# Attention units on one Trainium2 core: values one unit behind, ahead of the scores, with turned tiles in other PSUM banks

**Trace summary.** The page is one execution under the profiler, slowest core; times in us unless marked ns, Lnnn a source line. Parts: engine busy times, 40 slices in busy tenths (PEclk is TensorE's granted clock), DMA queues, the critical chain, the costliest instruction groups (busy, mean ns, idle before and its releaser), DMA issues.

```text
span 1520.4 us, 42945 instructions
## 1 busy us (share of the span) xinstructions
PE 1397.3 (92%) x13530; PEld 988.7 (65%) x13530; DVE 1145.9 (75%) x2839; ACT 1080.2 (71%) x2411; POOL 925.4 (61%) x1422
## 2 busy tenths in 40 slices
PE   2999999999999999999596999999997999999996
PEld 1666666666666666666364566666665788888885
DVE  2688887888788888888597799999996565666564
ACT  1888888888888888888364456555555777777774
POOL 0266665656565656565787799999993344444443
PEclk9999999999999999999799899999998999999998
DMA  8000000000000000000000000000000000000000
GB/s 244 7 9 5 7 7 5 7 5 7 5 7 5 7 5 7 5 7 4 1 0 0 0 1 0 0 0 0 0 1 2 1 14 14 14 10 10 14 14 21
DMA packets 31928, 18.04 MB, mean 12 GB/s; under 512 B 2704, under 2 KB 30480, under 8 KB 31888
## 3 DMA queue, kind: packets, MB, share of 16 engines
q1 hardware_dynamic: 29008, 14.18, 3.4%
q10 hardware_dynamic: 2880, 3.35, 0.7%
HBM read 13.33 MB, written 4.19 MB: 12 GB/s over the span
## 4 chain that ended last, share of the span: by engine, by line
PE 65%; DVE 18%; issue 5%; POOL 5%; SPq 2%; POOLq 2%; ACT 2%; DVEq 1%; DMA 0%; ACTq 0%
PE bank L641 21%; PE bank L448 8%; PE bank L419 7%; PE bank L407 7%; DVE bank L1233 5%; DVE prod L1224 5%; PE bank L392 4%; PE bank L428 3%; DVE kvl L1214 3%; PE bank L437 3%; PE bank L412 2%; DVE mxT L1066 2%; PE bank L393 2%; PE bank L394 2%; POOL rs L1341 2%
## 5 line engine op out<-in xcount | busy, mean ns | idle before, releaser
L1060 DVE TENSOR_REDUCE m<-bank 128x4 f32<-128x512 f32 x512 | 329.0, 684 | 61.3 <-PE bank L407 52.8
L767 ACT ACTIVATE probs<-bank 128x1024 f32<-128x1024 f32 x256 | 248.2, 1021 | 41.6 <-PE bank L437 38.8
L1370 POOL TENSOR_TENSOR kx<-kT,cst 128x512 fp32r<-128x512 f32 x128 | 133.4, 1042 | 190.3 <-ACT kT L746 178.0
L749 ACT ACTIVATE qx<-bank,bqs,cst 128x128 f32<-128x128 f32 x512 | 194.2, 478 | 0.0
L1472 POOL TENSOR_TENSOR hal<-gated,hah 128x512 fp32r<-128x512 f32 x64 | 82.0, 1292 | 171.9 <-ACT hah L944 171.8
L448 PEld LDWEIGHTS bank<-probs,vz 128*32 128x32 f32 x4096 | 104.0, 109 | 97.5 <-DVE on L1075 52.0
L1436 POOL TENSOR_TENSOR kv<-va,phi 128x1152 f32<-128x1152 f32 x64 | 157.3, 2458 | 8.8 <-DVE phi L1207 8.8
L407 PE MATMUL bank<-kx,qr 32*128 32x512 f32 x512 | 137.4, 496 | 20.9 <-DVE mxT L1066 19.9
L419 PE MATMUL bank<-qx,kT 32*128 32x512 f32 x1024 | 155.1, 617 | 0.0
L953 ACT ACTIVATE hid<-bank,scol 128x512 f32<-128x512 f32 x128 | 88.5, 691 | 86.3 <-PE bank L641 86.1
L448 PE MATMUL bank<-probs,vz 128*32 128x128 f32 x4096 | 138.4, 276 | 1.5 <-DVE on L1075 1.5
(11 more groups left out here) (199 smaller groups left out, 3818.1 us busy)
## 6 DMA issues: line engine op xcount, KB each, us to landing
xTw<-in_xT SPq DMA_DIRECT2D x64, 64.0 KB, 1.8
X<-in_x SPq DMA_DIRECT2D x8, 512.0 KB, 10.2
out_y<-X SPq DMA_DIRECT2D x16, 256.0 KB, 2.3
w<-in_h1T ACTq DMA_DIRECT2D x1, 1024.0 KB, 10.5
w<-in_h2T ACTq DMA_DIRECT2D x1, 1024.0 KB, 13.7
cst<-in_cst SPq DMA_DIRECT2D x1, 392.0 KB, 3.7
w<-in_w3T ACTq DMA_DIRECT2D x1, 256.0 KB, 5.8
w<-in_w1T ACTq DMA_DIRECT2D x1, 256.0 KB, 6.1
```

The source lines that it names most:

```text
L749: last = act.activation(qx[r][:, j, :], PJ[:, 0:P], ACT.Identity, bias=bqs[b][:, j:j + 1], scale=cst[:, C_MQ + j:C_MQ + j + 1])
L767: act.activation(probs[b][:, 2 * half:2 * half + 2].rearrange("p g j q -> p (g j q)"), S[:, half * 1024:(half + 1) * 1024], ACT.Exp).then_ ...
L1060: dve.tensor_reduce(m32[b][:, g, 0:J], M[:, g % 2 * 512:(g % 2 + 1) * 512].rearrange("p (j k) -> p j k", k=P), AX.X, ALU.max, negate=True) ...
L1370: pool.tensor_tensor(kx[r][:], kT[r][:].unsqueeze(1).to_broadcast([P, J, P]), cst[:, C_MK:C_MK + J].unsqueeze(2).to_broadcast([P, J, P]), ...
```

**Old kernel.**

- median of 3 runs: 1521.72 us (1521.66 to 1522.55)
- profiled execution, its time: 1522.57 us
- its span: 1520.4 us
- PE busy: 1397.3 us, 92%
- DVE busy: 1145.9 us, 75%
- ACT busy: 1080.2 us, 71%
- POOL busy: 925.4 us, 61%

**Reference program.**

```python
def _mha(x, W_in, b_in, W_out, b_out, mask):      # 16 heads of 8, windows of 128
    qkv = x @ W_in.T + b_in
    q, k, v = jnp.split(qkv, 3, axis=-1)
    q, k, v = (heads(q), heads(k), heads(v))
    scores = jnp.einsum('bhqd,bhkd->bhqk', q, k) * scale + mask   # mask adds 1 above the diagonal
    a = jax.nn.softmax(scores, axis=-1)
    o = jnp.einsum('bhqk,bhkd->bhqd', a, v).transpose(0, 2, 1, 3).reshape(B, T, D)
    return o @ W_out.T + b_out
...
local_out = _sliding_window_attn(x @ proj_local, Wl_in, bl_in, Wl_out, bl_out, 128)
global_out = _sliding_window_attn(x @ proj_global, Wg_in, bg_in, Wg_out, bg_out, 128)
fused = w[0] * local_out + w[1] * global_out
x = layernorm(x + (fused - mu) * rsqrt(var + eps) * ln_gamma + ln_beta)
```

**Patch.** On TensorE the values go from two units behind to one, and from behind the scores to in front of them; the output projection follows them, and the turns of sums and of results stand ahead of the projections, with the turn of the maxima last. Turned maxima go to the projections' bank, turned results to the values' bank, and the output projection to a bank of the maxima, with the waits that this needs. ScalarE reads the keys and the plain queries, then the values' result of the same unit, then writes the masked queries. VectorE fuses earlier, and reads the turned maxima last.

```diff
-        TR, TO, Y = psum[4][:, 0:P], psum[5][:, 0:P], psum[6][:, 3 * P:4 * P]
+        TR, TO, Y = PJ[:, 3 * P:4 * P], OB[:, 0:P], psum[4][:, 0:P]
...
-            def max_scores(u, r, g):
+            def max_scores(u, r, g, y):
                 if g == 0:
                     pe.wait_ge(q_ready, u + 1)
                     pe.wait_ge(kx_ready, u + 1)
-                    wait(pe, mxT_ready, u)
-                elif g == 1:
-                    wait(pe, onT_ready, u - 4)
-                else:
+                elif g >= 2:
                     pe.wait_ge(m_read, G * u + g - 1)
+                    if g == 2:
+                        wait(pe, y_read, y)
...
             def turn_max(u, b):
                 pe.wait_ge(m_read, G * u + G)
+                wait(pe, mxT_ready, u)
...
             def values(u, b, r):
                 wait(pe, on_ready, u)
+                wait(pe, onT_ready, u - 1)
...
-            def turn_back(u, maxima):
+            def turn_back(u):
                 pe.wait_ge(on_ready, u + 1)
                 wait(pe, onT_ready, u)
-                pe.wait_ge(m_read, G * maxima)
...
-            def out_project(w, i):
+            def out_project(w, i, maxima):
                 pe.wait_ge(onT_ready, 2 * w + 2)
+                pe.wait_ge(m_read, maxima)
                 wait(pe, y_read, w)
...
                     maximum(0)
                     maximum(1)
+                    if there(u - 1, UNITS):
+                        values(u - 1, 1 - b, (r - 1) % RING)
+                    if b == 1 and there(w - 2):
+                        out_project(w - 2, i, G * (u + 1) + 1 if next_one else G * UNITS)
                     if here:
                         scores(u, r)
-                    if there(u - 2, UNITS):
-                        values(u - 2, b, (r - 2) % RING)
                     maximum(2)
                     maximum(3)
                     if here:
                         shift(u, b)
                         mask()
+                    if there(u - 1, UNITS):
+                        turn_sums(u - 1)
+                    if there(u - 2, UNITS):
+                        turn_back(u - 2)
                     if there(u + 3, UNITS):
                         project(u + 3, 1 - b)
                     if next_one:
-                        turn_max(u + 1, 1 - b)
-                    if there(u - 3, UNITS):
-                        turn_back(u - 3, u + 2 if next_one else UNITS)
-                    if b == 1 and there(w - 2):
                         if not there(u + 3, UNITS):
                             pe.wait_ge(v_ready, UNITS)
-                        out_project(w - 2, i)
-                    if there(u - 2, UNITS):
-                        turn_sums(u - 2)
+                        turn_max(u + 1, 1 - b)
...
-            def read_qkv(u, b, r, w):
+            def read_qkv(u, b, r):
                 act.wait_ge(qkv_done, u + 1)
                 wait(act, s_done, G * (u - 3))
-                wait(act, y_read, w)
+                wait(act, mxT_ready, u - 1)
                 act.activation(kT[r][:], ...).then_inc(k_ready, 1)
                 act.activation(qr[r][:], ...)
+            def mask_queries(u, b, r):
                 for j in range(J):
                     last = act.activation(qx[r][:, j, :], ...)
...
                     if there(u + 3, UNITS):
-                        read_qkv(u + 3, 1 - b, (r + 3) % RING, w - 2 + b)
+                        read_qkv(u + 3, 1 - b, (r + 3) % RING)
+                    if there(u, UNITS):
+                        read_sums(u)
+                    if there(u + 3, UNITS):
+                        mask_queries(u + 3, 1 - b, (r + 3) % RING)
                         read_values(u + 3, (r + 3) % RING)
-                    if there(u - 1, UNITS):
-                        read_sums(u - 1)
...
                     if b == 0 and there(w - 3):
                         fused_stats(w - 3)
+                    if b == 1 and there(w - 2):
+                        fuse(w - 2)
...
                         reduce_max(u + 1, 1 - b, 3)
+                    if there(u - 2, UNITS):
+                        copy_back(u - 2, (r - 2) % RING, w - 3 + b)
+                    if there(u - 1, UNITS):
+                        normalise(u - 1)
+                    if next_one:
                         read_max(u + 1, 1 - b)
-                    if there(u - 3, UNITS):
-                        copy_back(u - 3, (r - 3) % RING, w - 3 + b)
-                    if b == 1 and there(w - 2):
-                        fuse(w - 2)
-                    if there(u - 2, UNITS):
-                        normalise(u - 2)
```

More of the change, by code:

```diff
@@ L479, in maximum @@
                         if next_one:
-                            max_scores(u + 1, (r + 1) % RING, g)
+                            max_scores(u + 1, (r + 1) % RING, g, w - 1 if b else w - 2)
                     maximum(0)
                     maximum(1)
+                    if there(u - 1, UNITS):
+                        values(u - 1, 1 - b, (r - 1) % RING)
+                    if b == 1 and there(w - 2):
+                        out_project(w - 2, i, G * (u + 1) + 1 if next_one else G * UNITS)
                     if here:
                         scores(u, r)
-                    if there(u - 2, UNITS):
-                        values(u - 2, b, (r - 2) % RING)
                     maximum(2)
```

**Forecast.** A ring of values, scores and exponentials, ruled by ScalarE in every second unit, was to bound the attention stage: mean 5.38 us a unit, taken as 5.35, so 0.04 x 128 = 5 us less, 1516 us, within 1502 to 1531.

**Outcome.** Run time went down by 1.0%.

| | before | after |
|---|---|---|
| median | 1521.89 us (4 runs, 1521.66 to 1522.55) | 1506.67 us (4 runs, 1505.23 to 1507.40) |
| ratio | 1 | 0.9898, 95% interval 0.9881 to 0.9915 |
| span of the profiled execution | 1520.4 us | 1505.1 us |
| PE busy | 1397.3 us | 1364.5 us |
| ACT busy | 1080.2 us | 1073.0 us |

What follows compares the result with a forecast made beforehand.

Steps and rivals of the forecast that it cites:

- the first maxima's wait goes: TensorE, attention stage: first maxima no longer wait for the previous unit's turned maxima in their bank, main source of idle time.
- the work of TensorE is the same, so at most its idle 0.15 us a unit can be won: Attention stage: matmul work is unchanged, so the most that can be won is 0.15 x 128 = 19 us.
- values, scores and exponentials form a ring that bounds the kernel: Attention stage: values need both exponentials, now ahead of the next scores; TensorE's side 4.96 us, 5.56 with the output projection.
- the sum: Attention unit's time added from its rows and handovers: 5.56 us with the output projection, 5.2 without, mean 5.38.
- ScalarE's side: Units without output projection: values 1.01, result read 0.38, masked queries 1.53, exponentials 1.94, about 0.4 net handovers; estimated 5.2 us.
- the long unit: Every second attention unit, holding the output projection: 5.56 us by addition, TensorE's own work nearer 5.5.
- The way to the other side: Attention stage: handovers each 0.1 to 0.15 us longer, units up some 0.2, stage about 20, kernel near 1538; slower overall 0.32.

**Why the prediction was nearly right, and which of its steps were off.**

The forecast was 1516 us, faster by 5; the kernel took 1506.67, faster by 15.2 us (ratio 0.9898, 0.9881 to 0.9915). The direction and the range held, the size was a third of what came. That it said faster at all was in part luck: the margin was 5.39 against 5.35 us a unit, and the terms behind it were off by up to 0.23 us.

**Main cause.** The turned maxima and the turned results left the banks of the maxima. Before, TensorE could not write the next maxima until VectorE had read those tiles. With only these two tiles moved in the kernel before (and the turns of sums and results therefore ahead of that of the maxima), the kernel took 1499.48 us, 22 us less than before (ratio 0.9854, 0.9838 to 0.9871), and a unit fell from 5.39 to 5.21 us. Both had to go: with the turned maxima alone moved it took 1521.14 us, and the maxima waited for VectorE's copy of the turned results in place of its read of the turned maxima; the turned results alone were not moved in any run. In the trace before, keeping the two engines apart shows as 15.5 us of idle TensorE between 120 and 700 us, which is 0.14 us a unit. With the tiles moved the idle time of a unit fell from 0.15 to 0.04 us, and the busy time from 5.24 to 5.17, as a part of the waiting had lain in rows that count as busy. The Trainium skill, "PSUM — Partial Sum Buffer", section "PSUM bank collisions raise a hardware error", says that two engines on one bank and the same 32 partitions at a time raise an error even at different columns. No run here tried a collision.

**What the rest of the change gave and took.** Values ahead of the scores, with the rest of the new order and the new banks, give about as much as the moved tiles: with all else as changed but the values two units behind, the kernel took 1474.34 us, 25 us less than with the moved tiles alone. In the kernel with the moved tiles alone the scores wait for the exponentials (1.41 and 0.96 us by turns, 0.86 before the change); with the values ahead of them that wait is gone and they take 1.07. How much of the 25 us is this and how much the rest of the order was not tested. Values one unit behind then close a ring: values, scores, shift and mask, exponentials, values. Between one and two units behind lie 32 us (1506.67 against 1474.34), so the ring takes more than the new order had given. The whole change is 22 and 25 us won and 32 lost, and 7 us slower than the moved tiles alone, although it shortens TensorE's busy time in a unit from 5.24 to 5.00 us; TensorE idles 0.25 us in a unit, and waits there for the exponentials. These prices hold for the order in which the parts were added here.

**Step: "the first maxima's wait goes".** This held: that wait is not in the trace after.

**Step: "the work of TensorE is the same, so at most its idle 0.15 us a unit can be won".** This was wrong, although the gain stayed under that bound. Idle time went up from 0.15 to 0.25 us, and busy time went down by 0.24, with the same matmuls. Busy time is no measure of work here: the turn of the maxima was a row of 0.27 to 0.33 us in the chain where it waited for a VectorE reduction, and takes 0.11 where the turns ahead of it cover that wait. From the end of the mask to the next maxima, without the output projection, the chain had 1.54 us before in the unit where the maxima do not wait, 1.30 with the two tiles moved, and 1.19 after the change (306.79 to 307.98).

**Step: "values, scores and exponentials form a ring that bounds the kernel".** The mechanism was right, and the run with values two units behind shows it. For the unit with the output projection the sum said 5.56 us, and 5.54 was measured. For the other one it said 5.2 and 4.97 was measured, and here lies the miss in size. ScalarE's side was put at its rows one behind another plus 0.4 us for the values' read and the handovers, less an overlap. In the trace it goes from the end of the values to the first exponential in 1.89 us (0.38, 1.50 and 0.30 with their overlap), and from the last exponential to the values in 0.05. This 0.23 us in every second unit is 0.23 x 64 = 15 us by the sum, more than the whole miss of 9. That ScalarE's side rules this unit held: ScalarE waits for the mask only in the other ones, 19 times in 38. The sum was also rounded the helpful way. Its terms for ScalarE's side add up to 5.26 and not to 5.2, which makes the mean 5.41, slower than the 5.39 of before; and the mean was then lowered from 5.38 to 5.35 because TensorE's own work in the long unit was taken to be nearer 5.5, where 5.54 was measured. The measured mean is 5.25.

**The way to the other side**, handovers of the ring longer by 0.1 to 0.15 us each, did not come: the one from the last exponential to the values was 0.04 to 0.05 us, not 0.15. Its price was off too: 0.2 us in each of 128 units is 26 us, which on top of the forecast gives 1542 and not 1538.

**What was not seen.** The new order of the turns, on TensorE and VectorE, has no term in the forecast, and the new place of the values hangs on it: with projections and the turn of the maxima put back in front of the turns of sums and results, and VectorE's read of the turned maxima back in front of its normalising, the kernel took 1595.36 us (ratio 1.0475, 1.0454 to 1.0496), as the values then waited 0.7 us in each unit for VectorE to read the sums out of their bank. And a bank of the maxima cannot keep the turned maxima in the new order: with them put back there, and VectorE reading them first, it took 1607.75 us (ratio 1.0555, 1.0535 to 1.0575), of which a part is that same wait of the values, 0.4 us in each unit.

What stays open: about 4 us between the gain of a unit in the middle of the stage (0.14 us x 127) and the gain of the stage (14 us) lie in its first and last units, and why these gain less is open. The place of the values ahead of the scores was not priced by itself: with values two behind and behind the scores the kernel took 1526.63 us, but the output projection had come into the ring of scores and exponentials too.

**What to carry to other kernels.**

When an engine at 97% busy waits for another engine's read of a tile, look for the tiles that merely share a bank with its next output, and move all of them: of the two here, moving one only passed the wait on to the other. Before work is moved nearer to what it depends on, write down the ring that this closes and its length by the timeline, with the overlap that the rows show; one unit more of distance was worth 32 us here. In a busy pipeline the time of a block between two fixed points of the chain says more than busy and idle, since a wait can hide in a busy row.

**What the runs showed of the hardware that was not expected.**

A set of scores, four groups of 32 rows in eight records of about 0.6 us, takes 1.07 us in one go in the changed kernel: the records overlap. Cut in halves by a wait for the exponentials it took 1.45 us (values two units behind and behind the scores), and counted as busy throughout. The Trainium skill, "TensorEngine Tiling (Array Packing)", section "Key Properties", says that different tiles can load weights and multiply in parallel; the trace agrees, with eight records of 0.64 us on average in 1.07 us.
